# Delta stage of an eight-core megakernel: another order of slots on each engine

### What is the reference?

```python
q = silu(conv4(x @ Wq)); k = silu(conv4(x @ Wk)); v = silu(conv4(x @ Wv))   # 16 heads of 128
q, k = l2norm(q), l2norm(k)
beta = sigmoid(x @ Wb)
g = -exp(A_log) * softplus(x @ Wf1 @ Wf2 + dt_bias)
for t in range(T):                       # state S, per batch and head
    S = S * exp(g[t])
    upd = (v[t] - k[t] @ S) * beta[t]
    S = S + outer(k[t], upd)
    o[t] = (q[t] @ S) * scale
out = (rmsnorm(o) * o_norm_w * silu(x @ Wg + bg)) @ Wo
```

### What does the change do?

The tables of slots of part A get other entries, and the order of the parts in a slot changes on ScalarE, VectorE and GpSimd; it stays "B0 C0 A0 B1 C1 A1 B2 C2 A2" on TensorE. No operation is added, removed or resized.

```diff
--- before.py
+++ after.py
@@ -1206,26 +1206,26 @@
     QT0 = HALF_T - QPAD
     (Q0, K0, V0, G0, QS0, KS0, VT0, GT0) = range(0, 16, 2)
 
-    LIN = ((0, 0), (0, 1), (0, 2), (1, 0), (1, 1), (2, 0), (2, 1), (3, 0), (4, 0), (4, 1), (5, 0), (6, 0), (7, 0), (7, 1), (8, 0), (8, 1))
-
-    TAKE = ((0, 0), (0, 1), (0, 2), (1, 0), (1, 1), (2, 0), (2, 2), (3, 0), (4, 1), (4, 2), (5, 1), (6, 1), (7, 0), (7, 1), (8, 0), (8, 1))
-    SILU = ((1, 0), (1, 1), (1, 2), (2, 1), (2, 2), (3, 1))
-    SOFT = ((4, 0), (5, 2))
-    DECAY = ((7, 0), (7, 1))
-
-    LOGS_NEXT = (3, 2)
-
-    CONV = ((0, 1), (0, 2), (1, 0), (1, 2), (2, 1), (3, 0))
-    SUM = ((4, 2), (6, 0))
-    NORM_Q, NORM_K = ((6, 0), (6, 1)), ((6, 2), (7, 2))
-
-    SQUARE = ((2, 0), (2, 1), (3, 0), (3, 1))
-    TIMES_BETA = ((7, 2), (8, 1))
-
-
-    SPLIT_HIGH = {(1, 2): D_G, (6, 0): D_Q, (6, 2): D_K, (7, 2): D_V, (8, 0): D_F2}
-    SPLIT_LOW_POOL = {(3, 2): D_G, (8, 0): D_Q, (8, 2): D_F2}
-    SPLIT_LOW_DVE = {(8, 0): D_K, (8, 2): D_V}
+    LIN = ((0, 0), (0, 1), (0, 2), (1, 0), (1, 1), (2, 0), (2, 1), (3, 0), (3, 1), (4, 2), (5, 1), (6, 0), (6, 2), (7, 0), (7, 2), (8, 1))
+
+    TAKE = ((0, 0), (0, 1), (0, 2), (1, 0), (1, 2), (2, 1), (3, 0), (3, 1), (4, 2), (5, 0), (5, 1), (6, 2), (7, 0), (7, 1), (8, 0), (8, 1))
+    SILU = ((0, 2), (1, 0), (1, 2), (2, 0), (2, 2), (3, 1))
+    SOFT = ((4, 1), (5, 1))
+    DECAY = ((5, 2), (8, 1))
+
+    LOGS_NEXT = (3, 1)
+
+    CONV = ((0, 1), (0, 2), (1, 0), (1, 1), (2, 1), (3, 0))
+    SUM = ((5, 0), (6, 1))
+    NORM_Q, NORM_K = ((7, 2), (8, 0)), ((6, 2), (7, 2))
+
+    SQUARE = ((1, 0), (2, 0), (3, 0), (3, 2))
+    TIMES_BETA = ((7, 1), (7, 2))
+
+
+    SPLIT_HIGH = {(2, 0): D_G, (6, 0): D_K, (7, 1): D_V, (7, 2): D_Q, (8, 2): D_F2}
+    SPLIT_LOW_POOL = {(3, 0): D_G, (8, 0): D_Q, (8, 1): D_F2}
+    SPLIT_LOW_DVE = {(8, 0): D_V, (8, 1): D_K}
     FREE_AFTER = {D_Q: K0, D_K: V0, D_V: G0, D_F2: QS0, D_G: GT0 + PB}
     with ExitStack() as ctx:
         f1_parts = [ctx.enter_context(nc.sbuf_tensor(f"dl_f1_part{n}", [P, T], F32R)) for n in range(2)]
@@ -1732,7 +1732,7 @@
                     nc.scalar.activation(onorm[:, b, :], onorm[:, b, :], ACT.Exp, scale=-0.5).then_inc(c_rs.sem, 1)
 
             act.wait_ge(cleared, len(CLEAR))
-            turns("B0 C0 A0 B1 C1 A1 B2 C2 A2", A, Bp, Cp, close=logs_next)
+            turns("A0 B0 C0 B1 C1 A1 C2 A2 B2", A, Bp, Cp, close=logs_next)
 
         @block.vector
         def _(dve):
@@ -1900,7 +1900,7 @@
                     dve.wait_ge(*c_add.at(i - 1, m + 1))
                     nc.vector.tensor_tensor(X[:, m, HALF_T:T], X[:, m, HALF_T:T], bank_c[m][:, 0:HALF_T], ALU.add).then_inc(c_add.sem, 1)
 
-            turns("C0 B0 A0 B1 C1 A1 B2 C2 A2", A, Bp, Cp)
+            turns("A0 B0 C0 A1 B1 C1 B2 A2 C2", A, Bp, Cp)
 
         @block.gpsimd
         def _(pool):
@@ -1984,7 +1984,7 @@
                     pool.wait_ge(*c_nrm.at(i, k + 1))
                     nc.gpsimd.tensor_tensor(o[:, k, :], o[:, k, :], gate[:, k, :], ALU.mult).then_inc(c_gate.sem, 1)
 
-            turns("B0 C0 A0 B1 C1 A1 B2 C2 A2", A, Bp, Cp)
+            turns("B0 C0 A0 A1 B1 C1 C2 B2 A2", A, Bp, Cp)
 
 
 class Constants:
```

### Where does the old version spend its time?

The page is one execution under the profiler, slowest core; times in us unless marked ns, Lnnn a source line. Parts: engine busy times, 40 slices in busy tenths (PEclk is TensorE's granted clock), DMA queues, the critical chain, the costliest instruction groups (busy, mean ns, idle before and its releaser), DMA issues. The chain is left out here.

```text
span 1063.1 us, 16414 instructions; the slowest of 8 cores (1056.6 to 1063.1 us)
## 1 busy us (share of the span) xinstructions
PE 897.5 (84%) x4919; PEld 709.5 (67%) x4919; DVE 578.8 (54%) x1302; ACT 568.6 (53%) x1262; POOL 527.5 (50%) x765
## 2 busy tenths in 40 slices
PE   4865999999869999856887988979889798889768
PEld 2324777777546777524776877868778688779646
DVE  3343455455425444565677675767757677555211
ACT  2834444444335555356484765747667485654332
POOL 0101444444204666414777675876757677677100
PEclk8967999999959999986899999989999899899758
DMA  6002246111011000043100101001010101000000
GB/s 186 13 0 75 88 159 193 40 40 41 1 32 40 1 1 1 0 113 100 45 4 19 47 20 57 21 7 50 21 56 21 53 4 31 1 11 2 1 0 11
DMA packets 16746, 42.70 MB, mean 40 GB/s; under 512 B 4066, under 2 KB 7266, under 8 KB 15730
## 3 DMA queue, kind: packets, MB, share of 16 engines
q1 hardware_dynamic: 16660, 41.65, 12.6%
HBM read 41.35 MB, written 0.29 MB: 39 GB/s over the span
## 5 line engine op out<-in xcount | busy, mean ns | idle before, releaser
L1973 POOL TENSOR_TENSOR dl_kq<-dl_kq,dl_dec 128x256 f32<-128x256 f32 x112 | 79.9, 713 | 113.8 <-PE dl_k L1445 113.8
L1445 PE MATMUL dl_k<-dl_kq,dl_ks 128*128 128x128 f32 (+1 forms) x896 | 111.7, 278 | 2.6 <-POOL dl_ks L1976 1.6
L1445 PEld LDWEIGHTS dl_k<-dl_kq,dl_ks 128*128 128x128 f32 x896 | 107.2, 194 | 3.9 <-issue 2.2
L1410 PE MATMUL dl_a<-XN_part,dl_w_part 128*128 128x512 f32 (+2 forms) x384 | 85.6, 362 | 19.5 <-DVE XN L1782 13.8
L756 POOL TENSOR_TENSOR att_prob<-att_prob,att_inv 128x128 f32<-128x128 f32 (+1 forms) x64 | 46.0, 719 | 80.6 <-DVE att_inv L780 79.0
L1976 POOL TENSOR_TENSOR dl_ks<-dl_ks,dl_dec 128x256 f32<-128x256 f32 x112 | 85.6, 764 | 0.0
L1859 DVE TENSOR_TENSOR dl_tm<-dl_tm,dl_t 128x256 f32<-128x256 f32 x112 | 46.5, 416 | 69.2 <-PE dl_t L1480 68.6
L1410 PEld LDWEIGHTS dl_a<-XN_part,dl_w_part 128*128 128x128 f32 x384 | 60.7, 197 | 31.7 <-DVE XN L1782 17.4
L568 PE MATMUL att_lin<-XN_part,att_qk_part 128*128 128x512 f32 x192 | 61.0, 456 | 10.1 <-ACT att_qk_part L661 10.1
L1045 POOL TENSOR_TENSOR moe_up_part<-moe_up,moe_up_part 128x512 fp32r<-128x512 f32 x25 | 31.9, 1278 | 68.5 <-ACT moe_up_part L993 68.5
L1480 PE MATMUL dl_t<-dl_z,dl_ts 128*128 128x128 f32 x384 | 61.6, 304 | 1.8 <-ACT dl_z L1687 1.8
(11 more groups left out here) (275 smaller groups left out, 2347.9 us busy)
## 6 DMA issues: line engine op xcount, KB each, us to landing
dw_proj<-in_delta_w SPq DMA_DIRECT2D x8, 1152.0 KB, 5.8
att_w<-in_attn_w SPq DMA_DIRECT2D x16, 512.0 KB, 4.0
moe_up<-in_ff_up SPq DMA_DIRECT2D x5, 1024.0 KB, 6.8
dl_beta<-beta_rows SPq DMA_DIRECT2D x16, 256.0 KB, 3.5
moe_down<-in_ff_down SPq DMA_DIRECT2D x5, 512.0 KB, 8.5
dw_out<-in_delta_w SPq DMA_DIRECT2D x8, 256.0 KB, 5.4
moe_up<-in_ff_up SPq DMA_DIRECT2D x1, 1280.0 KB, 8.2
memory_w<-in_l0w SPq DMA_DIRECT2D x1, 1024.0 KB, 9.9
```

The lines of the kernel that those rows point to most:

```text
L1410: mm = nc.tensor.matmul(out[:, 0:width], w_parts[w][:, b, (KC * m + c) * P:(KC * m + c + 1) * P], rhs(x, c), start=n == 0, stop=n == len(p ...
L1445: mm = nc.tensor.matmul(bank_k[b][:, c * CH:c * CH + reads * HALF], ks[p][:, at], second, start=True, stop=True)
L1973: nc.gpsimd.tensor_tensor(halves_of(keys, 1), halves_of(keys, 1), bcast(d[:, :, 0], 2, half), ALU.mult).then_inc(b_kd.sem, 1)
```

### How long did it take before?

| what | before |
|---|---|
| time, median of 3 | 1065.53 us (1063.8 to 1065.56) |
| profiled execution: its time | 1065.04 us |
| its span on the slowest core | 1063.1 us |
| PE busy | 897.5 us (84%) |
| PEld (weight loads) busy | 709.5 us (67%) |
| DVE busy | 578.8 us (54%) |
| ACT busy | 568.6 us (53%) |
| POOL busy | 527.5 us (50%) |
| mean granted TensorE clock, cores 0 to 7 | 0.917 to 0.926 |

### What was predicted before the run?

TensorE was taken to bound the delta stage, idling mostly for VectorE's taps. Gains of 3.4 and 1 us a pair, less 0.8 and 0.7, gave 2.9 a pair, 23 us over eight: 1,042 us, range 1,030 to 1,058.

### Did it help?

The edit saved 4.8% of the run time.

The kernel after takes 1013.17 us (median of 4; the kernel before beside it 1064.66 us). The ratio is 0.9515, with a 95% interval of 0.9494 to 0.9537: 4.85% faster, some 51.5 us. The prediction said 1,042 us, 1,030 to 1,058.

The account below looks back on a forecast made before the run.

Parts of the forecast that it names:

- the wait of the projections for the taps: Delta stage: a projection may overwrite its PSUM bank only after VectorE's three taps on it; TensorE stood 50.8 us over eight pairs.
- the wait in slot 3: Second gate projection waits 3.79 us for VectorE's taps; part A ahead of B and C in k=0 takes off some 3.4 us.
- the smaller ones: Smaller waits for taps: the same order in slot 1, and A first in k=1, should shorten them by 1 us a pair.
- the two deductions: Charges per pair: 0.8 us for later r and masks on VectorE; 0.7 us for later Q norms, second decay and moved splits.
- the forecast 2.9: Net gain of 2.9 us a pair in the delta stage, after both charges.
- the other engines' moves counted as zero: Moves on engines other than VectorE were counted as zero gain, apart from the 0.7 us a pair allowance for new waits.
- the 23 us of the whole forecast: Total gain over the delta stage: 2.9 us a pair over eight pairs.

### Why the prediction had the direction and the place right, and less than half of the size

**The main cause, shown.** One group of convolution taps (those on the second V projection, in slot 3) stood in VectorE's queue behind operations that waited for TensorE, while their own input was ready. TensorE then stood 3.8 us for these taps in six of the eight rounds, and ran at half clock afterwards. Moving only these taps ahead gave 29.3 of the 51.5 us; putting only them back into the changed kernel cost 26.3 us. VectorE's new order of parts, which moves them and the K taps, gave 33.0 us alone. The other 18.7 us need the moved entries of the tables or the new orders of ScalarE and GpSimd.

**Right: TensorE is what bounds the stage, and the wait of the projections for the taps is where it loses.** These waits fell from 50.8 to 15.3 us over the stage.

**Right in sum, by two misses that cancel: the waits for taps.** The prediction took 3.4 us a round off the wait in slot 3, for each of eight rounds, and 1 us a pair off the smaller ones: 35 us in all. They fell by 35.5 us. In the six rounds with all parts at work the wait of slot 3 fell by 3.5 us, as forecast, but in the first two it had been 1.26 and 2.50 us and is 1.34 and 0.71: the fall is 22.9 us in sum and not 27. The smaller waits fell by 12.6 us, 1.6 us a pair, almost all of it at the K taps (13.8 to 2.3 us).

**Not met in the whole change: the two deductions.** The prediction charged 0.8 us a pair for masks and r that come later on VectorE, and 0.7 us for new waits from the moved norms, decay and splits. In slot 3 of the kernel after, the later r ended at 746.88 us, before its reader at 747.26; over the whole stage TensorE waits 0.5 us for r and 0.5 us for the masks. A new wait did come, for ScalarE's copies ahead of a level's products, 8.4 us or 1.05 us a pair; but 8.7 us of waits for VectorE's copies went at the same time. TensorE's idle time fell by 35.0 us, 4.4 us a pair, and the prediction had 2.9. That is 12 us of the miss. The victims were real, though, as long as only VectorE's order changed: then the waits for taps fell by 36.6 us but the idle time by 25.2 us, 3.2 us a pair, close to the forecast 2.9.

**Wrong: the other engines' moves counted as zero.** The prediction gave the orders of ScalarE and GpSimd and the moved entries nothing but that deduction. The kernel with VectorE's order alone took 1031.84 us and the whole change 1013.17: on top of it these moves are worth 18.7 us, 9.8 us of idle time (140.4 to 130.6) and 8.5 us of busy time (889.6 to 881.1). VectorE's order alone gave 33.0 us, some 10 us more than the 23 us of the whole forecast, and TensorE's busy time accounts for 7.9 us of that (897.5 to 889.6): the clock again.

**Wrong: no term for the clock.** The sum counted only waits. In the kernel before, the granted clock was 0.59 and 0.56 in the two windows of 2 us behind a wait of 3.79 us, and 0.83 to 0.91 in a 20 us window of each round; after, it is 1.00 throughout from 500 to 940 us. TensorE's busy time for the same matmuls fell by 16.4 us. With the 12 us of idle time that makes 28.4 us, which is the gap between the forecast 23 us and the measured 51.5. The "TensorE: Matmul & The Clock Gate" page of the Trainium skill says, in its part on the clock gate, that the throttled state is the default and "activity releases the throttle". The trace agrees: the clock fell behind the idle stretch at 775.06 to 778.85 us, and was at 1.00 again at 784 us, after TensorE had been busy throughout 780 to 784.

**The clock's own price** was isolated by filling the wait of the kernel before with 14 products of constants a round. The windows from 520 to 940 us stayed at 1.00 and the time fell from 1065.83 to 1058.56 us, although the taps were ready no earlier. So about 7 us are the dips of slot 3 by themselves. TensorE's busy time for the kernel's own work fell by 12.2 us in that run, but its idle time, the filled stretches included, rose by 6.0 us: a part of the faster work only turned into other waits.

**Open: which moved entries give the last 18.7 us.** They were not tried apart. From 550 to 870 us, with VectorE's order alone, TensorE waited 10.2 us for VectorE's copies dl_t and 4.1 us for its masks dl_bt, and neither is in the list of the whole change there. Of the 10.2 us, five waits of 1.33 us stood behind copies that took over four times their median beside a split on GpSimd. The wait for the masks stood behind a norm of Q in slot 6, which the whole change moves to slots 7 and 8. So the traces suggest the moved norm and GpSimd's moved splits. A third candidate is the projections and sums of squares that now stand at the ends of slots, between a level's product and the transposes that read VectorE's copy.

### What carries over to other kernels?

When several engines walk one table of slots, look in each engine's queue for an operation whose input is ready but that stands behind one that waits for the bottleneck: moving it ahead costs nothing where what it delays has slack before its own reader, as r had here, and the timeline shows that slack directly; where the delayed operation has none, as the masks of slot 6 with VectorE's order alone, its own entry has to move too. Price a wait of TensorE of some microseconds with what follows it too: read the granted clock in short windows behind the wait, and the time of the same matmuls at either level; and expect less than that in kernel time, here 7 us for 12.2 us of busy time. A wait that is the same in all steady rounds can be shorter in the first ones: list it round by round before multiplying. If the rows show no victim of a move, put a sum for one into the range and not into the forecast.

### What did the runs show of the hardware that was not expected?

- Adding work made the kernel faster: 98 products of constants in idle stretches, 23.0 us of busy time, brought 6.5 to 7.3 us.
- VectorE's copy dl_t (128x256, fp32, SBUF to SBUF) has a median of 295 ns, but with VectorE's order alone 13 copies from 500 to 900 us took 0.91 to 1.38 us, 8 with the one entry of taps moved (0.88 to 1.43 us), and one each in the kernels before and after. All 22 of the kernel before and of these two experiments lie beside GpSimd's split of 1.27 us (L1916) and end 0.15 us after it, however late in it they began (one began 0.01 us ahead of it): the copy of 1.38 us started at 728.45 and ended at 729.83 us, the split ran from 728.41 to 729.68. The "SBUF — State Buffer" page of the Trainium skill states, under "SBUF: two separate sides", that GpSimd and VectorE contend for a shared port pair where VectorE runs in a mode with two ports, as in an fp32 copy within SBUF, and that the pair is "an exclusive lock, not a bandwidth split": whichever starts first has it for its whole instruction. The trace agrees with that reading in these 22 places; no run moved GpSimd's operation alone. Such a long copy costs only where TensorE is due for it: with the one entry of taps moved, the waits for dl_t over the stage stayed at the 9.8 us of the kernel before.
